# Another slot table for the conversions of w1, and block 2's queries two slots sooner, in a kernel of gated local attention and a feed-forward layer

### What does this kernel compute?

```python
def reference(x, ctx, g_xattn, g_ffn, w1, b1, w2, b2):
    # x, ctx: 16 x 512 x 512; 16 heads of 32; keys within +-128 of the query
    q, k, v = layernorm(x), ctx, ctx
    s = q @ k.T / sqrt(32), -1e9 outside the band
    x = x + tanh(g_xattn) * softmax(s) @ v
    h = relu(layernorm(x) @ w1.T + b1)            # w1: 2048 x 512
    o = quantize_4_3(h) @ quantize_4_3(w2).T + quantize_5_10(b2)
    return x + tanh(g_ffn) * quantize_5_10(o)
```

### What was edited?

The w1 conversions go from one every fourth slot, from 12 to 72, to a table of 16 slots; the loads and the low halves follow from the same table. Block 2's queries (statistics, normalization, split, transposition, packed copy and the row DMAs) come two slots sooner. The load of the picks (constant rows of ones that stand behind the keys' rows) for key block 2 goes from slot 0 to slot 9, which is behind the row DMAs of block 1's queries and block 2's keys.

```diff
-Q_LATER, K_LATER = {1: 5, 2: 8}, {2: -2}
+Q_LATER, K_LATER = {1: 5, 2: 6}, {2: -2}
...
-W1_AT, W1_STEP = 12, 4
+W1_AT = (6, 12, 20, 28, 30, 36, 40, 44, 46, 57, 59, 62, 65, 67, 70, 72)
 W1_FIRST = (0, 1, 2, 9)
 AFTER_KEYS = 9
...
+                if t == AFTER_KEYS:
                     load_picks(2)
-                if t == AFTER_KEYS:
                     load_x(3)
                     load_picks(3)
...
-                    if t == (W1_FIRST[f] if f < W1_STAGES else W1_AT + W1_STEP * (f - W1_STAGES) + 2):
+                    if t == (W1_FIRST[f] if f < W1_STAGES else W1_AT[f - W1_STAGES] + 2):
                         if f >= W1_STAGES:
                             sp.wait_ge(w1_lo_done, 2 * (f - W1_STAGES + 1))
                         sp.dma_start(w1_stage(f), w1t[f]).then_inc(w1_landed[f % W1_STAGES], 16)
...
-                        if t == W1_AT + W1_STEP * f + 1 + part:
+                        if t == W1_AT[f] + 1 + part:
                             pool.wait_ge(w1_hi_done, f + 1)
...
-                    if t == W1_AT + W1_STEP * f:
+                    if t == W1_AT[f]:
                         act.wait_ge(w1_landed[f % W1_STAGES], 16 * (f // W1_STAGES + 1))
```

### What did one profiled run look like?

The page is one execution under the profiler, slowest core; times in us unless marked ns, Lnnn a source line. Parts: engine busy times, 40 slices in busy tenths (PEclk is TensorE's granted clock), DMA queues, the critical chain, the costliest instruction groups (busy, mean ns, idle before and its releaser), DMA issues.

```text
span 232.8 us, 6688 instructions; the slowest of 8 cores (229.1 to 232.8 us)
## 1 busy us (share of the span) xinstructions
PE 218.4 (94%) x2556; PEld 163.4 (70%) x2556; DVE 148.1 (64%) x463; ACT 154.8 (66%) x422; POOL 91.3 (39%) x145
## 2 busy tenths in 40 slices
PE   5869888999799799999999999999999999999995
PEld 5835455566577688875588888866888885688863
DVE  2898889889747488658896865588757204700004
ACT  3697876786898579875779788876877641133310
POOL 6713987886484779913323203231221110000000
PEclk9999999999999999888999999999999999999999
DMA  3796957756546464352113200001100000110002
GB/s 135 227 207 157 203 144 248 219 144 204 139 138 166 118 174 135 97 157 68 48 45 70 70 3 3 0 3 42 51 1 3 4 0 0 48 45 3 0 0 90
DMA packets 12335, 21.01 MB, mean 90 GB/s; under 512 B 2256, under 2 KB 2512, under 8 KB 12304
## 3 DMA queue, kind: packets, MB, share of 16 engines
q1 hardware_dynamic: 12304, 20.60, 31.6%
HBM read 13.38 MB, written 2.10 MB: 66 GB/s over the span
## 4 chain that ended last, share of the span: by engine, by line
PE 72%; DMA 7%; SPq 6%; DVE 5%; POOL 4%; issue 2%; ACT 2%; POOLq 0%; DVEq 0%
PE f_bank L961 34%; PE f_bank L980 10%; PE o_bank L1008 7%; PE t_bank L1067 6%; DMA y<-in_L_ffn_w 5%; PE s_bank L1113 5%; PE f_bank L1035 3%; SPq L434 3%; PE m_bank L940 2%; SPq L424 2%; DMA keys<-packed_k 2%; DVE masked L814 2%; PE m_bank L916 1%; POOL w_lo L541 1%; POOL w_q L534 1%
## 5 line engine op out<-in xcount | busy, mean ns | idle before, releaser
L814 DVE CUSTOM_DVE_ANT_0 masked<-s_bank,mask 128x256 f32<-128x256 f32 (+1 forms) x128 | 61.3, 485 | 16.8 <-PE s_bank L1113 14.8
L629 ACT ACTIVATE probs_t<-t_bank 128x256 f32<-128x256 f32 (+1 forms) x128 | 54.7, 436 | 9.3 <-PE t_bank L1067 8.4
L515 POOL TENSOR_SCALAR_AFFINE_SELECT probs_t<-probs_t 128x512 f32<-128x512 f32 x48 | 31.7, 675 | 67.7 <-ACT probs_t L629 67.7
L599 ACT ACTIVATE hq<-f_bank,b_sb 128x256 fp8e4<-128x256 f32 x64 | 30.4, 475 | 36.1 <-PE f_bank L961 35.9
L647 ACT ACTIVATE masked<-masked,nbias 128x256 f32<-128x256 f32 (+1 forms) x80 | 44.4, 555 | 0.7 <-DVE nbias L814 0.7
L1113 PE MATMUL s_bank<-keys,queries 96*128 96x256 f16 (+1 forms) x128 | 38.8, 303 | 4.6 <-DVE keys L687 2.2
L1067 PE MATMUL t_bank<-queries,keys 128*128 128x128 f16 x320 | 39.5, 222 | 1.0 <-ACT probs_t L629 0.6
L961 PE MATMUL f_bank<-xt_hi,w_hi 128*128 128x256 f16 x256 | 38.7, 274 | 0.1
L961 PE MATMUL f_bank<-xt_hi,w_lo 128*128 128x256 f16 x256 | 38.8, 274 | 0.0
L961 PE MATMUL f_bank<-xt_lo,w_hi 128*128 128x256 f16 x256 | 38.8, 274 | 0.0
L1067 PEld LDWEIGHTS t_bank<-queries,keys 128*128 128x128 f16 x320 | 23.8, 98 | 15.7 <-issue 6.3
(11 more groups left out here) (120 smaller groups left out, 281.9 us busy)
## 6 DMA issues: line engine op xcount, KB each, us to landing
w_raw<-in_L_ffn_w SPq DMA_DIRECT2D x16, 256.0 KB, 3.7
y<-in_L_ffn_w SPq DMA_DIRECT2D x16, 256.0 KB, 3.6
x<-in_x SPq DMA_DIRECT2D x8, 256.0 KB, 3.7
ctx_sb<-in_ctx SPq DMA_DIRECT2D x8, 256.0 KB, 3.9
queries<-packed_q SPq DMA_DIRECT2D x14, 128.0 KB, 2.7
out_y<-y SPq DMA_DIRECT2D x7, 256.0 KB, 2.0
keys<-packed_k SPq DMA_DIRECT2D x12, 128.0 KB, 2.9
queries<-packed_q SPq DMA_DIRECT2D x14, 64.0 KB, 2.9
```

The costliest lines, as they stand in the source:

```text
L515: nc.gpsimd.affine_select(out=corner, in_=corner, compare_op=ALU.is_ge, fill=0.0, base=0, pattern=[[0, GRP], [-1 if before else 1, P]], ch ...
L599: nc.scalar.activation(hq[:, f, s % 2, :], f_bank[(f + 1) % 2][:, 0:HALF * P], ACT.Relu, bias=b1_sb[:, f:f + 1], saturate=False).then_inc( ...
L629: nc.scalar.activation(probs_t[:, u % PROBS, h % GRP, 0:width * P], tile[:, 0:width * P], ACT.Exp, scale=SCALE).then_inc(expt_done, 1)
L814: nc.vector.tensor_tensor_reduce(masked[:, m % 3, 0:width * P], tile[:, 0:width * P], mask[:, col:col + width * P], scale, BIG, ALU.add, A ...
```

### How fast was the old version?

| what | value |
|---|---|
| median of 3 runs | 235.89 us (233.77 to 237.51) |
| the profiled execution | 234.53 us |
| its span, slowest core | 232.8 us (cores: 229.1 to 232.8) |
| TensorE busy | 218.4 us (94%) |
| VectorE busy | 148.1 us (64%) |
| ScalarE busy | 154.8 us (66%) |
| GpSimd busy | 91.3 us (39%) |
| granted clock, mean of the slowest core | 0.988 |

### Faster or slower?

New time over old: 1.0078, so slower.

Twelve runs of each kernel, side by side: 236.9 us with the change (234.42 to 240.31) against 234.59 us before (233.19 to 238.83). The ratio of the two is 1.0078, with a 95% interval from 1.0043 to 1.0113: a loss of 1.8 us (0.0078 x 234.6), clear of noise and under 2%. The profiled execution took 236.46 us, with a span of 234.7 us on its slowest core, core 6.

The account below looks back on a forecast made before the run. TensorE was taken to bound the kernel from 80 to about 200 us. Gains of 0.9 and 1.4 us (together 2.3), less 0.7 us for small waits, net 1.6: 235.9 - 1.6 = 234.3 us, range 231.6 to 237.2 us.

Parts of the forecast that it names:

- wait of TensorE for key rows at 40 us: At 40.05 us block 2's scores wait for packed key rows; rows landing sooner were to give 0.9 us back.
- wait for GpSimd's `q_split` at 77 us: TensorE's wait for GpSimd, delayed by a w2 piece; with no w1 work in slots 50 to 56, 1.4 us gained.
- late tiles of w1: From slot 56 on, seven tiles are converted instead of five; 0.7 us was charged for small waits.
- two slots sooner for 1.7 us sooner in time: Block 2's queries, at 0.85 us a slot, come about 1.7 us sooner, so key rows land before the scores ask.
- the way to a slower kernel: After slot 56 ScalarE and GpSimd fall behind TensorE, giving 237.7 us; no separate chance given.
- forecast about 18: GpSimd's busy time from 80 to 100 us: 15.34 us before, about 18 of 20 afterwards, short of the limit.

### Why was the forecast wrong?

**The cause.** The forecast was a gain of 1.6 us: 0.9 us for a wait of TensorE for key rows at 40 us, 1.4 us for its wait for GpSimd's `q_split` at 77 us, less 0.7 us for late tiles of w1. The kernel lost 0.78% (1.8 us, interval 0.43 to 1.13%) to two edits near the start. One is the first w1 conversion, moved from slot 12 to slot 6; the other is block 2's queries, two slots sooner. With both put back the changed kernel ran at 0.999 of the time before (0.9952 to 1.0027). Each made alone in the kernel before cost time: slot 6 a ratio of 1.0069, the queries 1.0046. Each put back alone left a loss, 1.0048 without slot 6 and 1.0038 without the earlier queries. The intervals of these ratios overlap, so the times do not tell which of the two costs more, nor whether their costs add up. The starts of the slots do tell for a core on which the tile was there in time (core 4): with the queries alone moved slot 20 came 2.1 us later than before, with all of the change but the queries 0.9 us, and with both 2.1 us, so there the one cost hides the other.

**Slot 6.** The forecast did not look at the early end of the new table; it counted only the tiles that went late. That is the step that failed. ScalarE's stream is in order, and in slot 6 it has just ended its start-up copies. The conversion stands in front of the copy of the maxima rows, for which TensorE waits. Even with the tile there it costs 0.63 us of ScalarE. On three of the eight cores (1, 5 and 6) the tile wasn't there, and ScalarE waited 1.5 to 1.9 us for it. ScalarE on core 6 of the changed kernel (start us, us, what, and the idle time before it):

```profile
15.28 2.00 ACT L588 ACTIVATE keys<-keys 32x1024 f16<-32x1024 f16 x2
18.88 0.63 ACT L653 ACTIVATE w_hi<-w_raw 128x512 f16<-128x512 f32 x1 [1.60 <-DMA w_raw<-in_L_ffn_w]
19.53 0.59 ACT L633 ACTIVATE queries<-t_bank 32x512 f16<-32x512 f16 x1
```

and on core 4 of the kernel before:

```profile
15.59 2.00 ACT L588 ACTIVATE keys<-keys 32x1024 f16<-32x1024 f16 x2
17.62 0.59 ACT L633 ACTIVATE queries<-t_bank 32x512 f16<-32x512 f16 x1
```

Between the last start-up copy and the row copy there are now 1.60 us of waiting and 0.63 us of conversion. The three w1 loads issued at about 9 us landed after 7.0 to 7.3 us on core 4 and 10.6 to 11.7 us on core 6, and the kernel before shows the same spread (7.2 to 8.1 us on its core 6, 10.7 to 11.5 us on its core 5). It never waited, because it first asked for the tile at 20.5 us or later. The DMA engines were 0.77 to 0.87 busy from 5 to 12 us on the three cores read (1, 4 and 6). The Trainium skill (DMA: Bandwidth & Descriptors, "Issuing engines are not separate DMA queues") says that transfers started by ScalarE, SyncE or GpSimd all run on the same 16 DMA engines and interleave there, so another issuing engine would not give these loads engines of their own. No run here shows that, as SyncE issued all the loads of this stretch. The slowest core sets the time, and the three cores with the wait are the three slowest of the profiled execution (234.1, 234.5 and 234.7 us, the others 230.7 to 232.4).

**The queries.** The forecast took two slots sooner for 1.7 us sooner in time, and booked it as a gain only. This step failed too: the transposition came 0.1 us sooner. Block 2's transposition on core 4, before (start us, us, what):

```profile
27.92 0.61 PE L916 MATMUL m_bank<-ident,q_split 128*128 128x128 f16 x8
```

and after:

```profile
27.81 0.61 PE L916 MATMUL m_bank<-ident,q_split 128*128 128x128 f16 x8 [0.68 <-POOL q_split L528]
```

The slot number fixes only the place in each engine's order. The inputs come when the chain of normalization, high half and low half is through. The first two steps did begin sooner (the normalization at 23.16 instead of 24.32 us, ScalarE's high half at 23.91 instead of 24.92 us). But GpSimd began the low half at 26.51 us, not earlier than before (25.98 us), because its work on `probs_t` stood ahead of it and waited for ScalarE's. With the queries moved alone it began at 25.53 us, on the same core 4, whose slot 0 came 0.6 us sooner in that run. Before, TensorE did the work of slots 18 and 19 ahead of this transposition. Now it waits, does the transposition, and has the two slots still to do. So slot 20 comes 2.1 us later; 0.5 us of it is won back by slot 24, where the transposition used to be in the way. With the queries moved alone 0.4 of the 2.1 us is there by slot 12 already, a stretch in which VectorE now has block 2's statistics; that these are its cause was not tested. The wait itself reads 0.68 us only: the cost of a misplaced instruction is that of all that stands behind it, not its own wait.

**The wait for the key rows.** It was forecast to go because the rows would land sooner. It went on all eight cores, but for the most part not by that. The four transfers of the key rows on the slowest core, core 1 before and core 6 after (start us, us, what):

```profile
34.46 2.34 SPq L424 DMA_DIRECT2D keys<-packed_k  x4
37.59 2.39 SPq L424 DMA_DIRECT2D keys<-packed_k  x4
```

Three cores waited for these rows in the kernel before: 1, 6 and 7 (0.9, 1.4 and 1.5 us). On cores 1 and 6 of the changed kernel the rows landed later (43.3 us after 40.1, and 41.9 after 40.7), and the wait went because TensorE itself came later, by the two costs above. On core 7 they did land sooner (40.3 us after 41.4). Nor was the wait of core 1 worth its 0.9 us: in the kernel before, slot 36 began 31.9 us and slot 48 45.8 us behind slot 0 on core 1, and the same on cores 0, 2 and 4, which had no such wait. Only the two longer waits went with a later slot 48 (46.5 us on core 6, 47.9 us on core 7, which also had a lower clock for a while). With slot 6 and the queries put back, four cores waited 0.7 to 1.1 us for these rows, and the ratio was 0.999 all the same. So the 0.9 us were no gain, and that the wait went was for the most part luck.

**The wait for `q_split`.** This part of the mechanism was right. In the four profiled kernels with the later tiles no core waits for the low half of block 5's queries; in the four with tiles 9 to 15 at the old places 12 of 32 cores do, for 0.2 to 1.6 us. But in the kernel before it stood on two cores only, 1.4 us on core 1 and 0.3 us on core 3. Reading one core's waits as the gain of the whole program was another error.

**The late tiles.** 0.7 us was charged for them, and the way to a slower kernel was looked for there. GpSimd did not fill up (14.2 us busy from 80 to 100 us on the slowest core, forecast about 18). ScalarE does come onto the chain from 85.7 to 91.6 us on core 4, with two conversions in it. Read by the slots, median of the eight cores of each profiled kernel:

| w1 tiles | slots 32 to 36 | slots 48 to 64 | slots 64 to 72 |
|---|---|---|---|
| before, and two more with the old late places | 4.2 | 25.1 to 25.5 | 9.6 to 9.8 |
| changed, and three more with the later tiles | 4.6 | 23.9 to 24.7 | 10.4 |

So the charge was there and of about the right size (0.6 to 0.8 us in slots 64 to 72). What the later tiles gave back in slots 48 to 64, about 1 us, paid for it and for little more, and 0.4 us went in slots 32 to 36. What costs there no run isolates: the middle of the table and the picks' load are in all the kernels that show it. That fits the rest of the table being worth nothing that the times can tell (0.999 with slot 6 and the queries put back). With the late tiles put back the ratio was 1.0115 (1.0078 to 1.0151), no better than with them late. That kernel has 4.6 us, 25.4 us and 9.8 us in the three columns.

The forecast time, 234.3 us, missed by 2.6 us, and the forecast change, -1.6 us, by 3.4 us. The range up to 237.2 us held the measured 236.9 us, but the direction was wrong. It held it by luck: the forecast counted from 235.9 us, and the kernel before ran at 234.59 us in the twelve runs. From there the same sum gives 233.0 us and a range up to 235.9 us.

### What carries over to other kernels?

In a program written slot by slot for in-order engines, moving an instruction to an earlier slot helps only if its inputs are there: take from the trace when the input comes (its landing on the slowest core, the end of its producer) and where in time the new slot lies, and compare the two. Otherwise it moves the whole queue behind it. A wait that a profile shows is not yet time to be won: compare cores with it and without it. For every edit look at both ends of what is moved, and at all cores, since the time is that of the slowest and landing times in the start-up burst differ by 4 us between cores.

### What did the runs show that was not expected?

The landing of one 256 KB load of w1 in the start-up burst took from 5.2 to 12.1 us over all profiled kernels and cores (7.0 to 11.8 us in these two), and which cores are late changes from run to run: 1, 5 and 6 in the changed kernel, 0, 3 and 5 before (10.0 us or more for the first of the three). The median over all the loads of w1 in a core's trace is 3.0 to 5.0 us.

In the changed kernel the three cores with the late tile also had a granted clock at the lower level (1.2 GHz) for 3.4 us from 21 us on, right after TensorE had waited. On core 6:

```profile
20.00:28.00 8.00, 6.97 (x67) 3.98 (x68) 4.97 (x20) 5.07 (x13) 3.52 (x6) 0.79 0.84 185
```

Slots 8 to 12 took 3.7 us there (10.7 - 7.0), against 2.8 us on core 4 (8.4 - 5.6), so the lower clock added an estimated 0.9 us. It doesn't follow the wait each time: with slot 6 alone moved a core waited 2.0 us for the tile, with the queries put back one waited 2.3 us, and both kept the full clock in this stretch. What decides it stays open.
